# Newton rounds of the inverse norms kept in a PSUM bank, and another order of independent work in a six-layer stack on 8 cores

## What was changed

In `norms_inverted` the clamped sums and the half step of each Newton round are kept in the PSUM bank that the sums of squares came in, in place of the SBUF tiles `ss` and `rh`; the product is associated in another way, and there are still 11 operations. The second half of the values, which uses the same bank, then waits for the end of the rounds ("newt") in place of the clamp. In the loops the calls are written from another starting point; beside that, these stand in another order in the steady part: GpSimd does `probs` of a unit for groups 2, 1, 0 and 3 with no `turned` between them, then `turned` for q half 0, k half 1, q half 1, the layer's tables, `attended_kept`, the root, and `turned` for k half 0. TensorE does `rows_of(mid, 0, 1)` ahead of `down(late)`, `rows_of(mid, 1, 1)` ahead of `probs_turned(old, 2)`, and `normed_turned` ahead of the spreading of the key norms. VectorE does `x_out` ahead of the first reciprocal and the maxima of group 3 after the first multiplication. ScalarE copies the groups out as 2, 0, 1, 3. Ahead of the stack, part of the calls of all four engines stand in another order, the matmuls on zeros among them (29 in all before and after, as 1, 10, 3, 4, 3, 8 in place of 10, 4, 3, 1, 3, 8); the first argument of `array_kept_busy` is not used by it.

```diff
--- before.py
+++ after.py
@@ -372,14 +370,14 @@
-            "xsT", "kA", "kB", "qA", "qB", "ksqA", "ksqB", "qsqA", "qsqB", "kmA", "kmB", "qmA", "qmB", "kaddA", "kaddB", "qaddA", "qaddB", "ss", "clamp",
+            "xsT", "kA", "kB", "qA", "qB", "ksqA", "ksqB", "qsqA", "qsqB", "kmA", "kmB", "qmA", "qmB", "kaddA", "kaddB", "qaddA", "qaddB", "ss",
-        bank = {"xT": pC[:, 1, 0:T], "qA": pC[:, 0, :], "qB": pC[:, 1, :], "kA": pC[:, 0, :], "kB": pC[:, 1, :], "ss": pC[:, 1, 0:T], "v0": pC[:, 0, :],
+        bank = {"xT": pC[:, 1, 0:T], "qA": pC[:, 0, :], "qB": pC[:, 1, :], "kA": pC[:, 0, :], "kB": pC[:, 1, :], "ss": pC[:, 1, 0:T], "ss_step": pC[:, 1, T:2 * T], "v0": pC[:, 0, :],
...
@@ -681,70 +679,67 @@
...
             x1_out_root(0)
             x1_root(1)
-            turned(0, 0, 0)
             turned(0, 0, 1)
+            layer_tables(1, 1)
+            x1_probs(1)
             turned(0, 1, 1)
             turned(0, 1, 0)
-            x1_probs(1)
+            turned(0, 0, 0)
             x1_out_root(1)
             probs(0, 2)
             probs(0, 1)
             probs(0, 0)
-            turned(1, 0, 0)
             probs(0, 3)
             turned(1, 1, 1)
+            turned(1, 0, 0)
+            turned(1, 0, 1)
+            turned(1, 1, 0)
+            root_of_variance(0)
             attended_kept(0)
-            turned(1, 0, 1)
-            root_of_variance(0)
-            turned(1, 1, 0)
+            later_tables(0)
             probs(1, 2)
-            layer_tables(1, 1)
             probs(1, 1)
             probs(1, 0)
             probs(1, 3)
-            turned(2, 0, 0)
-            turned(2, 0, 1)
-            attended_kept(1)
-            later_tables(0)
-            root_of_variance(1)
             turned(2, 1, 1)
             turned(2, 1, 0)
+            turned(2, 0, 1)
+            turned(2, 0, 0)
+            root_of_variance(1)
+            attended_kept(1)
             later_tables(1)
             later_tables(2)
             for h in range(3, UNITS + 3):
-                new, mid, old, late = h, h - 1, h - 2, h - 3
-                if mid < UNITS:
-                    probs(mid, 2)
-                    probs(mid, 1)
-                if new < UNITS:
-                    turned(new, 0, 0)
-                if mid < UNITS:
-                    probs(mid, 0)
-                    probs(mid, 3)
-                if new < UNITS:
-                    turned(new, 0, 1)
-                if mid < UNITS:
-                    attended_kept(mid)
-                if new < UNITS:
-                    turned(new, 1, 0)
-                if mid < UNITS:
-                    root_of_variance(mid)
-                if new < UNITS:
-                    turned(new, 1, 1)
-                if new < 2 * (DEPTH - 2):
-                    later_tables(new)
+                mid, old, late = h - 1, h - 2, h - 3
+                if 2 <= late < UNITS:
+                    probs(late, 3)
+                if 3 <= old < UNITS:
+                    turned(old, 0, 0)
+                    turned(old, 1, 1)
+                    turned(old, 0, 1)
+                if 3 <= mid < 2 * (DEPTH - 2):
+                    later_tables(mid)
+                if 2 <= late < UNITS:
+                    attended_kept(late)
+                    root_of_variance(late)
+                if 3 <= old < UNITS:
+                    turned(old, 1, 0)
+                if 2 <= old < UNITS:
+                    probs(old, 2)
+                    probs(old, 1)
+                    probs(old, 0)
         @block.tensor
         def _(pe):
...
@@ -1068,7 +1063,7 @@
             def values(n, j):
                 pe.wait_ge(done["xsT"], n + 1)
-                pe.wait_ge(done[("kmA", "clamp")[j]], n + 1)
+                pe.wait_ge(done[("kmA", "newt")[j]], n + 1)
                 pe.matmul(bank[f"v{j}"], xsT[:], weight(n, W_QKV + 2 * INNER + 512 * j, 512), start=True, stop=True).then_inc(done[f"v{j}"], 1)
             def squares_summed(n):
@@ -1172,69 +1167,69 @@
             kernel_placed()
             x0_values_film(1)
             kernel_transformed()
+            array_kept_busy(3, 1)
             x0_mean_turned(0)
             x0_film(0)
-            array_kept_busy(10)
+            array_kept_busy(0, 10)
+            array_kept_busy(2, 3)
             conv_forward(0)
-            array_kept_busy(4)
             conv_back(0)
-            array_kept_busy(3)
             x0_mean_turned(1)
-            x0_film(1)
-            array_kept_busy(1)
+            array_kept_busy(1, 4)
+            array_kept_busy(4, 3)
             f0_turned(0)
             f0_up(0)
-            array_kept_busy(3)
...
@@ -1247,30 +1242,39 @@
...
             x1_scores(1)
+            rows_of(0, 1, 0)
             rows_of(0, 1, 1)
-            rows_of(0, 1, 0)
+            squares_summed(0)
             values(0, 0)
-            squares_summed(0)
             x1_probs_turned(1, 0)
+            x1_probs_turned(1, 1)
             values(0, 1)
-            x1_probs_turned(1, 1)
+            key_norms_spread(0)
             query_norms_spread(0)
-            key_norms_spread(0)
             x1_outputs(1)
             x1_projected(1)
             scores(0)
             next_turned(1)
             rows_of(1, 0, 1)
             rows_of(1, 0, 0)
+            probs_turned(0, 2)
             rows_of(1, 1, 1)
+            rows_of(1, 1, 0)
             probs_turned(0, 1)
-            rows_of(1, 1, 0)
             probs_turned(0, 0)
-            probs_turned(0, 2)
             squares_summed(1)
             for h in range(3, UNITS + 3):
-                new, mid, old, late = h, h - 1, h - 2, h - 3
+                mid, old, late = h - 1, h - 2, h - 3
+                if 1 <= late < UNITS:
+                    probs_turned(late, 2)
+                if 2 <= old < UNITS:
+                    rows_of(old, 1, 0)
+                if 1 <= late < UNITS:
+                    probs_turned(late, 1)
+                    probs_turned(late, 0)
+                if 2 <= old < UNITS:
+                    squares_summed(old)
                 if late < UNITS:
                     probs_turned(late, 3)
                     outputs(late, 0)
@@ -1284,9 +1288,11 @@
                 if old < UNITS:
                     values(old, 0)
                     query_norms_spread(old)
+                if late < UNITS:
+                    normed_turned(late)
+                if old < UNITS:
                     key_norms_spread(old)
                 if late < UNITS:
-                    normed_turned(late)
                     next_residual(late)
                     gate_up(late)
                     linear_up(late)
@@ -1294,20 +1300,13 @@
                     scores(old)
                 if late < UNITS:
                     down_turned(late)
+                if mid < UNITS:
+                    rows_of(mid, 0, 1)
+                if late < UNITS:
                     down(late)
                 if mid < UNITS:
-                    rows_of(mid, 0, 1)
                     rows_of(mid, 0, 0)
-                if old < UNITS:
-                    probs_turned(old, 2)
-                if mid < UNITS:
                     rows_of(mid, 1, 1)
-                    rows_of(mid, 1, 0)
-                if old < UNITS:
-                    probs_turned(old, 1)
-                    probs_turned(old, 0)
-                if mid < UNITS:
-                    squares_summed(mid)
         @block.scalar
         def _(act):
@@ -1622,8 +1621,21 @@
             values_out(0, 1)
             x1_attended_out(1)
-            for h in range(3, UNITS + 3):
-                new, mid, old, late = h, h - 1, h - 2, h - 3
+            for h in range(3, UNITS + 4):
+                old, late, last = h - 2, h - 3, h - 4
+                if 0 <= last < UNITS:
+                    probs_turned_out(last, 3)
+                    attended_out(last, 0)
+                    attended_out(last, 1)
+                if 1 <= late < UNITS:
+                    values_out(late, 1)
+                    values_out(late, 0)
+                if 0 <= last < UNITS:
+                    gelus(last)
+                if 1 <= late < UNITS:
+                    gelu_table(late)
+                if 2 <= old < UNITS:
+                    exp_table(old)
                 if old < UNITS:
                     x_out_turned(old)
                 if late < UNITS:
@@ -1643,21 +1655,9 @@
                 if old < UNITS:
                     squared(old, 1, 0)
                 if late < UNITS:
+                    probs_turned_out(late, 2)
+                    probs_turned_out(late, 0)
                     probs_turned_out(late, 1)
-                    probs_turned_out(late, 0)
-                    probs_turned_out(late, 2)
-                    probs_turned_out(late, 3)
-                    attended_out(late, 0)
-                    attended_out(late, 1)
-                if old < UNITS:
-                    values_out(old, 1)
-                    values_out(old, 0)
-                if late < UNITS:
```

(162 more changed lines are left out.)

## The computation

```python
def attn_layer(x, Wqkv, qs, ksc, Wo):            # 16 heads of 64
    q, k, v = jnp.split(x @ Wqkv, 3, -1)         # then split into heads
    q = l2norm(q) * qs
    k = l2norm(k) * ksc
    q = q * cos * scale + rotate_half(q) * sin * scale
    k = k * cos * inv + rotate_half(k) * sin * inv
    out = local_attention(q, k, v)               # band of 32 + 1 keys, softmax
    return out @ Wo

def ffn_layer(x, g, bln, W1, b1, W2, b2):
    xn = (x - mu) / jnp.sqrt(var + 1e-05) * g + bln
    a, gate = jnp.split(xn @ W1 + b1, 2, -1)
    return a * jax.nn.gelu(gate, approximate=False) @ W2 + b2

for i in range(6):
    x = attn_layer(shift_tokens(x), ...) + x
    x = ffn_layer(shift_tokens(x), ...) + x
```

## Where the time went without the edit

| | |
|---|---|
| time, median of 3 runs | 462.25 us (461.73 to 462.53) |
| the profiled execution's own time | 462.72 us |
| its span on the slowest core | 459.7 us |
| spans of the 8 cores | 456.8 to 459.7 us |
| granted TensorE clock, mean of each core | 0.940 to 0.978 of full speed |
| PE (TensorE matmul) busy | 369.0 us, 80% |
| DVE (VectorE) busy | 295.0 us, 64% |
| ACT (ScalarE) busy | 259.5 us, 56% |
| POOL (GpSimd) busy | 176.5 us, 38% |
| chain that ended last, by engine | PE 49%, issue 20%, DVE 11%, POOL 10%, ACT 7% |

### One profiled run, no edit

The page is one execution under the profiler, slowest core; times in us unless marked ns, Lnnn a source line. Parts: engine busy times, 40 slices in busy tenths (PEclk is TensorE's granted clock), DMA queues, the critical chain, the costliest instruction groups (busy, mean ns, idle before and its releaser), DMA issues.

```text
span 459.7 us, 10685 instructions; the slowest of 8 cores (456.8 to 459.7 us)
## 1 busy us (share of the span) xinstructions
PE 369.0 (80%) x3912; PEld 304.0 (66%) x3912; DVE 295.0 (64%) x751; ACT 259.5 (56%) x806; POOL 176.5 (38%) x187
## 2 busy tenths in 40 slices
PE   0041995788988688988898989899898989898997
PEld 0020864678777467776776777777777867676786
DVE  0797768544645878586766666666667675757662
ACT  5922212165763328485748576666667584848562
POOL 0019002326051505277553636363544253525300
PEclk9999999789989799999999999999999999999999
DMA  5996000000003300000510032001500060000000
GB/s 136 290 323 260 3 1 1 0 0 3 1 1 107 129 2 1 1 2 1 185 51 1 1 118 120 1 1 40 198 2 1 1 236 2 1 1 2 1 8 6
DMA packets 4326, 25.81 MB, mean 56 GB/s; under 512 B 971, under 2 KB 2228, under 8 KB 3252
## 3 DMA queue, kind: packets, MB, share of 16 engines
q1 hardware_dynamic: 4276, 25.14, 16.4%
HBM read 25.01 MB, written 0.13 MB: 55 GB/s over the span
## 4 chain that ended last, share of the span: by engine, by line
PE 49%; issue 20%; DVE 11%; POOL 10%; ACT 7%; DMA 2%; SPq 1%; POOLq 0%; DVEq 0%; ACTq 0%
PE pD L1132 5%; PE pD L1123 5%; PE pC L1072 4%; PE pA L1024 4%; ACT arena L1356 4%; POOL arena L640 3%; PE pC L1065 3%; DVE arena L1673 3%; PE pC L1090 3%; PE pC L1081 2%; POOL arena L646 2%; PE pC L1098 2%; PE pD L1051 2%; PE pD L1000 2%; DMA tm<-tmask 2%
## 5 line engine op out<-in xcount | busy, mean ns | idle before, releaser
L646 POOL TENSOR_TENSOR arena<-arena,rsum 128x512 f32<-128x512 f32 x44 | 45.4, 1041 | 84.9 <-DVE rsum L1757 84.8
L1673 DVE TENSOR_TENSOR arena<-pC,tables 128x1024 f32<-128x1024 f32 x48 | 58.6, 1224 | 19.0 <-ACT arena L1349 18.8
L640 POOL TENSOR_TENSOR arena<-arena 128x512 f32<-128x512 f32 x48 | 60.9, 1272 | 12.7 <-DVE arena L1673 12.7
L1065 PE MATMUL pC<-xsT,WL 128*128 128x128 f32 x384 | 50.4, 280 | 10.7 <-DVE arena L1673 9.1
L1065 PEld LDWEIGHTS pC<-xsT,WL 128*128 128x128 f32 x384 | 45.7, 191 | 15.6 <-issue 14.8
L1356 ACT ACTIVATE arena<-pB,nm 128x128 f32<-128x128 f32 x96 | 35.0, 412 | 2.1 <-DVE nm L1741 2.0
L1356 ACT ACTIVATE arena<-pA,nm 128x128 f32<-128x128 f32 x96 | 34.5, 395 | 0.0
L1318 ACT COPY arena<-pC 128x512 f32<-128x512 f32 x24 | 14.1, 587 | 34.9 <-PE pC L1072 34.9
L1349 ACT ACTIVATE arena<-pC 128x512 f32<-128x512 f32 x48 | 30.6, 640 | 4.4 <-PE pC L1065 3.7
L1741 DVE TENSOR_REDUCE nm<-pB 128x4 f32<-128x512 f32 x24 | 16.4, 686 | 23.9 <-PE pB L1024 23.9
L757 PE MATMUL pA<-ident_sb,XD 128*128 128x128 f32 x2 | 0.9, 446 | 37.3 <-DVE XD L176 27.8
(11 more groups left out here) (330 smaller groups left out, 999.4 us busy)
## 6 DMA issues: line engine op xcount, KB each, us to landing
WL<-w_l SPq DMA_DIRECT2D x6, 2624.0 KB, 11.3
arena<-mw SPq DMA_DIRECT2D x1, 2048.0 KB, 14.8
WL<-mw SPq DMA_DIRECT2D x1, 2048.0 KB, 20.8
W<-w SPq DMA_DIRECT2D x1, 972.0 KB
R<-r SPq DMA_DIRECT2D x1, 840.0 KB, 12.7
W<-w SPq DMA_DIRECT2D x1, 568.0 KB, 13.4
rope_sb<-rope SPq DMA_DIRECT2D x1, 384.0 KB
B<-l_b SPq DMA_DIRECT2D x1, 384.0 KB
```

The source lines that it names most:

```text
L640: pool.tensor_tensor(r[:, 4 * x + 1 + half, :], r[:, 4 * x + 1 + half, :], r[:, 4 * x + 3 * (1 - half), :], ALU.add).then_inc(done[f"{name ...
L646: pool.tensor_tensor(prob[:, in_group(g), :], prob[:, in_group(g), :], rsum[:, in_group(g)].unsqueeze(2).to_broadcast([T, 4, T]), ALU.mult ...
L1065: ins = pe.matmul(bank[name][:, 128 * c:128 * c + 128], weight(n, W_QKV + x * INNER + 512 * half + 128 * c, 128), xsT[:], start=True, stop ...
L1673: dve.tensor_tensor(out_, src, tab, ALU.mult).then_inc(done[f"{name}m{b}"], 1)
```

## On the chip

The edit saved 1.1% of the run time.

The kernel after took 456.71 us (median of 10 runs, 455.24 to 457.77), the kernel before 462.12 us (10 runs, 460.27 to 462.90) beside it: a ratio of 0.9885, 95% interval 0.987 to 0.9901. That is 5.4 us, or 1.2%, faster.

A forecast was written before the change was run, and what follows sets the result against it. The prediction took the stack's chain, twelve successive units of 24.2 us, as the bound. At most 0.6 us less 0.1 to 0.3 us left 0.35 us net, 3.9 us over 11 units; lead-in zero: 458.4 us, range 455.0 to 462.8.

The forecast's parts named there:

- The step on the chain: Stack unit, softmax group 0: without GpSimd's addition (1.28 us) ahead, its product starts some 1.0 us earlier.
- the bound: Stack unit: at most 0.6 us is free, as the sums of squares also need ScalarE's last square.
- What the other moves take back: VectorE: `x_out` and group 3's maxima delay two multiplications, costing 0.1 to 0.3 us; 0.35 us net per unit.
- PSUM gains nothing by itself: Newton rounds: VectorE waits 0.94 us for TensorE after their last operation, so PSUM operands alone gain nothing.
- the later wait of the values: Values' second half: its wait stays hidden as long as the Newton rounds end before the projection.
- let the additions run beside the rounds: GpSimd: additions moved off the chain run beside the Newton rounds and end before their users need them.
- a possible slowdown from PSUM operands: Newton rounds: 0.1 us more per operation, 1.1 us for 11, above 0.94 us slack; slower overall had chance 0.15.
- The lead-in as zero, 1.5 us either way: Ahead of the stack: the reordered calls were counted as costing zero, with 1.5 us either way.
- 11 units alike: Stack: 0.35 us net per unit, over 11 units 3.9 us.

## Afterwards

### Why the prediction was right, and where it missed

The prediction was 458.4 us (range 455.0 to 462.8), faster; measured were 456.71 us against 462.12 us. A unit is one layer for one sequence, and its length is the time from one of ScalarE's copies of `xsT` to the next.

**The main cause.** GpSimd no longer does an addition of 1.28 us between the softmax products of a unit, and it can afford that since the Newton rounds keep sums and step in PSUM, so that the additions may run beside them. Moving one half-row of q ahead on TensorE adds about a third of the gain. Both GpSimd's order and the PSUM rounds are needed. In a kernel of the old code with the PSUM rounds, GpSimd's new order and one half-row of q moved ahead on TensorE, a unit of the stack took 23.62 us against 24.19 us, the same as with the full change (23.63 us), and the kernel 457.70 us. The same kernel with the rounds in SBUF took 475.85 us. The full change with GpSimd's old order took 464.27 us, with a unit of 24.17 us.

**The step on the chain: right in kind, and smaller than the bound.** The prediction said that GpSimd's addition needn't stand ahead of its product for group 0 of the softmax, and that of 1.0 us freed at most 0.6 us would come through, since the sums of squares also need ScalarE's last square. The sums now start 0.15 us after that square in place of 0.52 us, and TensorE no longer waits 0.70 us for GpSimd ahead of them. So this step gives 0.37 us; the bound of 0.6 us was read from the chain's rows, and by the timeline of the kernel before there were 0.52 us between the square and the sums. The full change with the half-row of q put back behind the second feed-forward product agrees: its unit is still 0.38 us shorter than before (23.81 against 24.19 us).

**What the other moves take back: wrong sign.** It said that the update of x and the maxima of group 3 would delay the multiplications and cost 0.1 to 0.3 us per unit, leaving 0.35 us. The unit gained 0.56 us. Before, ScalarE had to wait for the first half-row of q, which stood behind the second feed-forward product; with the half-row first, ScalarE runs from the copy of `xsT` to its last square in 7.80 us in place of 8.03 us. With only this swap undone in the full change, the unit was 0.18 us longer (23.81 us) and the kernel took 458.51 us. The update of x now waits 1.08 us for its product, but that left the multiplications where they were: the first starts 2.47 us after the copy of `xsT`, against 2.44 us before.

VectorE's lines in the kernel after, with that wait and the first multiplication:

```profile
270.70 0.29 DVE L1752 TENSOR_TENSOR XD<-pD,x_attended_b 128x128 f32<-128x128 f32 x1 [1.08 <-PE pD L1046]
270.99 1.20 DVE L1673 TENSOR_TENSOR arena<-pC,tables 128x1024 f32<-128x1024 f32 x1
```

**PSUM gains nothing by itself: right for the steady part, but the step was incomplete.** With the PSUM rounds alone in the old kernel the unit stayed at 24.19 us. Two things were missed here. First, the later wait of the values isn't hidden in the first unit: TensorE waits 1.62 us there for the last Newton operation, that unit goes from 27.68 to 29.53 us, and the kernel with this edit alone took 464.05 us, 0.4% more than before. Second, the prediction let the additions run beside the rounds without asking what that would do to operations that read two SBUF tensors. With the rounds in SBUF and all else changed the kernel took 478.10 us, 21 us more than with PSUM: in a steady unit two of the operations stretched from 0.29 us to 1.27 and 1.24 us, and in the second and third unit, where four additions stand beside the rounds, four took 1.14 to 1.26 us, which makes those two units 7.8 us longer together. The trace of the kernel before showed the price already: in its third unit, beside two additions, one of the operations took 1.26 us and the update of x followed the rounds without a wait. The prediction foresaw a possible slowdown from PSUM operands, 0.1 us each; they measured 0.29 to 0.30 us, as the SBUF ones with nothing beside them (0.29 us), but for the integer step (0.29 against 0.23 us). The runs that put the rounds back into SBUF also put back how the product is associated; that can't be the cause, as the same operations take 0.29 us in the same kernel once the additions are over.

The Trainium skill's page "SBUF — State Buffer", section "SBUF: two separate sides", says that VectorE and GpSimd share one pair of ports, locked for a whole instruction, and that VectorE operations with two SBUF inputs contend for it against a GpSimd operation that reads SBUF. The trace agrees for the additions: the stretched operations ended at 293.90 and 295.18 us, 0.1 to 0.2 us behind the ends of two additions. It doesn't agree for GpSimd's products of a tensor and a scalar: within two of them (295.01 to 296.87 us) VectorE finished three such operations, in 0.45, 0.29 and 0.55 us. There the measurement decides. And an operation with a single SBUF input, the integer step, stretched beside the additions as well. Where one of the two inputs is in PSUM, as in the kernel after, no operation of the rounds is above 0.30 us beside the same additions.

**The lead-in as zero, 1.5 us either way: outside its range in the profiled executions.** Up to the stack's first copy, the medians over the cores are 142.27 us before and 144.54 us after. Over all profiled kernels of this case with the old lead-in lists that time is 142.27 us (median of 32 cores), with the new ones 144.34 us, while the shortest are alike (141.43 and 141.52 us). With the new lists this time goes with TensorE's mean granted clock between 60 and 100 us: the nine cores with 0.91 or more there needed 141.5 to 142.2 us, the 23 others, with 0.71 to 0.87, needed 142.7 to 146.7 us. With the old lists all 32 cores had 0.72 to 0.87 there, and their median is still 142.27 us. This is a link between figures and not a shown cause. The moves at the entry into the stack give back about as much: the first unit takes 28.56 us in the full change and 30.66 us in the kernel that has only the PSUM rounds and the two moves. Which of the reordered calls cause either was not tried, the matmuls on zeros among them.

**Units 2 to 3 and the end.** The prediction counted 11 units alike at 3.9 us in all. The eight steady ones gave 4.5 us, unit 2 to 3 gave 1.36 us and the end 0.85 us; the lead-in and the first unit took 3.2 us back. Of the 1.36 us, keeping the rounds in PSUM gives about 0.2 us (that unit is 24.75 us with this edit alone, against 24.99 us), and with GpSimd's old order in the full change it is 24.79 us, so the rest needs the new order. By these medians the net is 3.6 us, while the median spans of the two profiled executions differ by 4.0 us and the times of the slowest core by 5.4 us. Most of what lies between 4.0 and 5.4 us comes from the profiled execution of the full change, which was a long one: its median core is at 454.15 us, against 452.85 us over twelve executions, 5.3 us below the 458.15 us before. If the missing 1.3 us lie in the lead-in, an estimate from these spans, it costs nearer 1 us in a typical execution than 2.3 us. So the predicted time was near partly by luck: the unit's gain was put too low, and the cost of the lead-in and the first unit, put at zero, pulls the other way.

### What to carry to other kernels

When an engine off the chain holds an operation between two that the chain needs, look where it idles and move the operation there; but then ask what the other engines do at that time. In this kernel small VectorE operations on SBUF tensors took up to four or five times as long beside GpSimd's additions of two SBUF tensors: if an operand comes from PSUM anyway, try keeping it there. Look in the trace before the change for a place where the two kinds of work already meet; here its third unit showed the price. A change that looks neutral on its own (here 0.4% slower) can be what lets another one pay, so test such pairs together and apart, and look at the first unit by itself, as a wait that is hidden in the loop may be bare there.

### What the runs showed of the hardware that was not expected

A 128x128 f32 operation of VectorE with both tensors in SBUF took 0.29 us alone and 1.27 us beside GpSimd's addition of two SBUF tensors (1.26 us each), but 0.29 to 0.55 us beside GpSimd's products of a tensor and a scalar. An integer operation with a tensor and a constant, with its one tensor in SBUF, took 0.23 us in the steady units of the kernel before and 0.55 to 1.15 us beside the additions. GpSimd's additions took 1.26 us each there and 1.25 us each beside the PSUM rounds (3.79 and 3.75 us for three), so it is VectorE that pays. Writing to and reading from PSUM in a dependent chain costs hardly more than SBUF: 0.33 us from start to start in both, but for the integer step (0.33 against 0.26 us), and 3.59 against 3.49 us for the eleven operations.
